# One graph layer on one core: the rows of one tile fetched by SyncE alone, 12 to a chunk, for a tile in every eleventh chunk

## The chip, the core and the metric

The kernel runs on one core of a Trainium2 chip. The metric is the device time of one execution in microseconds. The core has the engines TensorE (PE, with its weight loads shown as PEld), VectorE (DVE), ScalarE (ACT), GpSimd (POOL) and SyncE (SP). SP does no arithmetic; it runs the instructions that start DMA transfers, in order. ACT and POOL have instruction queues of their own from which they too start transfers.

## The reference

There are 6250 nodes with 64 features and 200000 edges with 64 features; the edges are sorted by their destination.

```python
features = x[src]                                        # one row per edge
Y = relu(concat([features, edge_attr], 1) @ M_W.T + M_b) # messages
Z = segment_sum(Y, dst, 6250)                            # added up by destination
H = relu(concat([x, Z], 1) @ U_W.T + U_b)
out = layernorm(x + H)
```

The product with M_W is split in two: `Y_rows = x @ M_W[:, :64].T + M_b` is computed once for each node and stored in DRAM, and for each edge the row `Y_rows[src]` is added to the edge's own product.

## The kernel before

**Chunks and tiles.** The edges are handled in chunks of 1024, eight tiles (0 to 7) of 128 edges: NC = 195 full chunks, numbered c = 0 to 194, and a short one, 195. For chunk c, SP loads the edge features (`load_edges`, L355, 256 KB, four buffers `edges`). PE turns them with four transposes into `p_edges_T` (L1000), ACT copies that to `edges_T` (L545), PE multiplies it into `p_messages` (`add_edges`, L1023), DVE adds the rows of `Y_rows` that lie in `gathered` (`add_rows`, L798), ACT applies the relu (`rectify`, L555), and PE multiplies the messages by a one-hot matrix of the destinations (`sum_window`, L1052), which DVE adds to the result (L814, L817).

**Four ways in which a row of Y_rows reaches `gathered`.** From chunk 5 (X) on:

- Tiles 0 to 5 of each chunk are *gathered* by POOL: one indirect DMA for each tile (L426), six for each chunk, into six buffers.
- Tile 7 of each chunk and tile 6 of most chunks are *picked*: DVE builds a one-hot matrix of the sources (L808), PE multiplies it with the whole of Y in 16 matmuls (`pick`, L1042), and DVE masks and sums the result (L768, L777). The four transposes of the next chunk's edges are laid between the first matmuls of a chunk's first pick.
- Tile 6 of a *row chunk* (before: every tenth, c = 20, 30, ..., 190) is fetched row by row by SP: 128 DMAs of 256 bytes into `row_tile`, whose addresses are registers. SP reads the source numbers from `row_sources` into its registers with one load instruction (`load_rows`, L389) and then starts one DMA for each (L393). It does 13 rows after each `load_edges`, counted back from the tile's end, so that the first of a tile's ten steps has 11 rows. ACT copies the finished tile to `gathered` (`copy_rows`, L562).
- Tile 6 of a *slow chunk* (before: every fourteenth, c = 23, 37, ..., 191) is fetched in the same way by ACT's queue, 10 rows for each chunk in 13 steps (`load_slow`: load L572, DMAs L576; `copy_slow`, L581).

So a chunk that is a row chunk or a slow chunk has one pick, every other one has two; before there are 18 + 13 chunks with one pick and 349 picks.

**What sets the order.** SP's program is one line: `load_edges(c)`, then the row step of c, then `load_edges(c+1)`. `load_edges(c)` waits until chunk c - 4 has been transposed, since there are four buffers; a row step waits, in its tile's first step only, until the tile that used the same `row_tile` has been copied. The edges of the next chunk are therefore started when SP has got through the rows of the one before. On PE the order is `add_edges(c)`, `sum_window(c-1)`, the picks of c + 1 with the transposes of c + 1 between them. Ahead of the chunks PE builds Y and DVE the index tables; after them the update, the layer norm and the store of the result follow.

```python
            for c in range(EDGE_SLOTS, NC + 1):
                load_edges(c)
                if c in row_steps:
                    ...
                    load_rows(*row_steps[c])
```

Of the kernel before, what the change touches and what calls it, by code (L numbers as in the profile page):

```python
# [6 lines left out]
def gnn_residual_layernorm_kernel(  # L7
# [14 lines left out]
    i32 = mybir.dt.int32  # L22
# [4 lines left out]
    P = 128  # L27
    N, D = x.shape
    NE = src.shape[0]
    TILES = 8  # L30
    PAIRS = TILES // 2
    CHUNK = TILES * P
    NC = NE // CHUNK
# [18 lines left out]
    G = 6  # L52
# [19 lines left out]
    UNCODED = TILES - CODED  # L72

    ROWS_TILE = TILES - 2
    ROWS_EVERY = 10
    ROWS_AT_ONCE = 13
    row_chunks = list(range(2 * ROWS_EVERY, NC, ROWS_EVERY))
    row_steps = {row_chunks[t] - s: (t, P - s * ROWS_AT_ONCE - ROWS_AT_ONCE)
                 for t in range(len(row_chunks)) for s in range(-(-P // ROWS_AT_ONCE))}
    assert ROWS_EVERY * ROWS_AT_ONCE >= P  # L80


    SLOW_EVERY = 14
    SLOW_AT_ONCE = 10
    SLOW_STEPS = -(-P // SLOW_AT_ONCE)
    slow_chunks = list(range(2 * SLOW_EVERY - 5, NC, SLOW_EVERY))
    slow_steps = {slow_chunks[t] - 2 - SLOW_STEPS + s: (t, s * SLOW_AT_ONCE, min(P, (s + 1) * SLOW_AT_ONCE))
                  for t in range(len(slow_chunks)) for s in range(SLOW_STEPS)}
    assert SLOW_STEPS + 1 <= SLOW_EVERY
    assert not any(c in row_chunks for c in slow_chunks)  # L90

    def picked_tiles(c):
        if not X <= c < NC:
            return []
        return [TILES - 1] if c in row_chunks + slow_chunks else [TILES - 2, TILES - 1]

    def gathered_tiles(c):
        if c == NC:
            return list(range(TT))
        return [j for j in range(TILES)  # L100
                if j not in picked_tiles(c) and not (c in row_chunks + slow_chunks and j == ROWS_TILE)]

    picks = [(c, j) for c in range(NC + 1) for j in picked_tiles(c)]
    picks_of = {c: [k for k, (d, j) in enumerate(picks) if d == c] for c in range(NC + 3)}
# [1 line left out]
    def gathered_by(c):  # L106
        return 16 * sum(len(gathered_tiles(d)) for d in range(c % G, c + 1, G))
# [9 lines left out]
    def chunk_rows(edge_values):  # L117
        return edge_values[0:NC * CHUNK].rearrange("(c n) -> c n", n=CHUNK)
# [13 lines left out]
    with ctx:  # L132
        def sb(name, shape, dt=fp32):
            return ctx.enter_context(nc.sbuf_tensor(name, shape, dt))
# [4 lines left out]
        Y_rows = nc.dram_tensor("Y_rows", [N, D], fp32, kind="Internal").ap()  # L139
# [3 lines left out]
        def sem(name):  # L143
            return ctx.enter_context(nc.semaphore(name))
# [6 lines left out]
        dst_last = sb("dst_last", [P, TT], i32)  # L151
        gathered = [sb(f"gathered{u}", [P, TILES * D]) for u in range(G)]
        row_sources = sb("row_sources", [len(row_chunks), P], i32)
        slow_sources = sb("slow_sources", [len(slow_chunks), P], i32)
        slow_tile = sb("slow_tile", [P, D])
        row_tile = [sb(f"row_tile{u}", [P, D]) for u in range(2)]
        edges = [sb(f"edges{u}", [P, TILES * D]) for u in range(EDGE_SLOTS)]
        edges_T = [sb(f"edges_T{u}", [P, PAIRS * P]) for u in range(SLOTS)]
# [118 lines left out]
        s_row_sources_loaded = sem("s_row_sources_loaded")  # L277
        s_rows_landed = [sem(f"s_rows_landed{u}") for u in range(2)]
        s_rows_copied = sem("s_rows_copied")
        s_slow_sources_loaded = sem("s_slow_sources_loaded")  # L280
        s_slow_landed = sem("s_slow_landed")
        s_slow_copied = sem("s_slow_copied")
        s_edges_T = sem("s_edges_T")
        s_edges_T_copied = sem("s_edges_T_copied")
        s_x_rows_T = sem("s_x_rows_T")
# [21 lines left out]
        s_Y_stored = sem("s_Y_stored")  # L307
# [16 lines left out]
        stores = sum((min(b1, NFULL) > b0) + (b1 > NFULL) for b0, b1 in groups)  # L324
# [9 lines left out]
        def _(sp):  # L334
# [33 lines left out]
            for g, (b0, b1) in enumerate(groups):  # L368
# [4 lines left out]
                if b1 > NFULL:  # L373
                    sp.dma_start(Y_rows[NFULL * W:N, :], Y[0:NLAST, NFULL, :]).then_inc(s_Y_stored, 16)

            sp.dma_start(slow_sources[:, :],
                         chunk_rows(src)[slow_chunks[0]:NC:SLOW_EVERY, ROWS_TILE:CHUNK:TILES],
                         allow_slow_non_contiguous=True).then_inc(s_slow_sources_loaded, 16)
            sp.dma_start(row_sources[:, :],
                         chunk_rows(src)[row_chunks[0]:NC:ROWS_EVERY, ROWS_TILE:CHUNK:TILES],  # L380
                         allow_slow_non_contiguous=True).then_inc(s_row_sources_loaded, 16)

            def load_rows(t, r0):

                r1, r0 = r0 + ROWS_AT_ONCE, max(r0, 0)
                if t >= 2 and r0 == 0:

                    sp.wait_ge(s_rows_copied, t - 1)
                _, ends = nc.values_load_multi_w_load_instructions(  # L389
                    row_sources[t:t + 1, r0:r1], engines=(mybir.EngineType.SP,), min_val=0, max_val=N - 1,  # L390
                    skip_runtime_bounds_check_because="the ends of edges are nodes")
                for r, end in zip(range(r0, r1), ends):
                    sp.dma_start(row_tile[t % 2][r:r + 1, :], Y_rows[bass.ds(end, 1), :]).then_inc(s_rows_landed[t % 2], 16)  # L393
# [74 lines left out]
        def _(act):  # L468
# [73 lines left out]
            def copy_edges_T(c):  # L542
                pairs = PAIRS if c < NC else TQ
                act.wait_ge(s_edges_T, c + 1)
                nc.scalar.copy(edges_T[c % SLOTS][:, 0:pairs * P], p_edges_T[:, 0:pairs * P]  # L545
                               ).then_inc(s_edges_T_copied, 1)
# [15 lines left out]
                nc.scalar.copy(gathered[c % G][:, ROWS_TILE * D:(ROWS_TILE + 1) * D], row_tile[t % 2][:, :]  # L562
                               ).then_inc(s_rows_copied, 1)

            def load_slow(t, r0, r1):

                if t == 0 and r0 == 0:
                    act.wait_ge(s_slow_sources_loaded, 16)
                    act.wait_ge(s_Y_stored, 16 * stores)
                if t >= 1 and r0 == 0:  # L570
                    act.wait_ge(s_slow_copied, t)
                _, ends = nc.values_load_multi_w_load_instructions(  # L572
                    slow_sources[t:t + 1, r0:r1], engines=(mybir.EngineType.Activation,), min_val=0,
                    max_val=N - 1, skip_runtime_bounds_check_because="the ends of edges are nodes")
                for r, end in zip(range(r0, r1), ends):
                    act.dma_start(slow_tile[r:r + 1, :], Y_rows[bass.ds(end, 1), :]).then_inc(s_slow_landed, 16)  # L576

            def copy_slow(c):
                t = slow_chunks.index(c)
                act.wait_ge(s_slow_landed, 16 * P * (t + 1))  # L580
                nc.scalar.copy(gathered[c % G][:, ROWS_TILE * D:(ROWS_TILE + 1) * D], slow_tile[:, :]  # L581
                               ).then_inc(s_slow_copied, 1)

            x_rows_of = XZ[0:D, 0:NFULL * W].rearrange("d (q two w) -> d q two w", two=2, w=W)
            pairs_T = x_pairs_T[:, 0:NFULL // 2 * W].rearrange("p (q w) -> p q w", w=W)

# [2 lines left out]
            for c in range(NC + 1):  # L589
                if X + SPREADS - 1 <= c + SPREADS < NC:  # L590
                    spread_src(c + SPREADS)
                if c < NC:
                    copy_edges_T(c + 1)
                if c + 1 < X:
                    copy_x_rows_T(c + 1)
                rectify(c)
                if c + 1 in row_chunks:
                    copy_rows(c + 1)
                if c + 1 in slow_chunks:
                    copy_slow(c + 1)  # L600
                if c in slow_steps:
                    load_slow(*slow_steps[c])
                if X < c <= X + 2:
                    two = c - X - 1
                    nc.scalar.copy(x_rows_of[:, :, two, :], pairs_T[two * D:(two + 1) * D, :, :])
                elif c == X + 3:
                    nc.scalar.copy(XZ[0:D, NFULL * W:NW * W],
                                   x_pairs_T[0:D, NFULL // 2 * W:(NFULL // 2 + 1) * W]).then_inc(s_XZ, 1)
# [19 lines left out]
        def _(dve):  # L628
# [152 lines left out]
            def add_rows(c):  # L781

                dve.wait_ge(s_summed, c + 1)
                if c < X:
                    sums = p_messages[c % SLOTS][:, :].rearrange("p (t d) -> p t d", d=D)
                    nc.vector.tensor_tensor(sums, sums, m_bias[:, :, :].to_broadcast([P, TILES, D]),
                                            ALU.add).then_inc(s_rows_added, 1)
                else:
                    cols = (TILES if c < NC else TT) * D
                    dve.wait_ge(s_gathered[c % G], gathered_by(c))  # L790
                    if c in row_chunks:
                        dve.wait_ge(s_rows_copied, row_chunks.index(c) + 1)
                    if c in slow_chunks:
                        dve.wait_ge(s_slow_copied, slow_chunks.index(c) + 1)
                    if picks_of[c]:
                        dve.wait_ge(s_pick_summed, picks_of[c][-1] + 1)
                    sums = p_messages[c % SLOTS][:, 0:cols]
                    nc.vector.tensor_tensor(sums, sums, gathered[c % G][:, 0:cols], ALU.add).then_inc(s_rows_added, 1)  # L798
# [356 lines left out]
```

## Time and profile before

| | before |
|---|---|
| median of 3 runs | 1638.07 us (1637.01 to 1640.62) |
| profiled execution | 1637.45 us |
| its span, first to last instruction | 1635.3 us |
| mean granted TensorE clock | 0.971 |
| busy: PE / DVE / POOL / ACT | 1518.1 / 1230.8 / 1129.5 / 248.2 us |
| row DMAs of SP / of ACT | 2304 / 1664 |
| picks | 349 |

Busy time counts arithmetic and data movement of an engine; loads into registers and the starting of DMAs are not in it, so SP has no line there. They are found in the chain of waits, in the timeline of SP (SPq) and in the list of one line's instructions. A time in such a view is in microseconds from the start of the span, unless it is marked ns.

### The profile page before, as it was taken

Reading aid. Unit: us, or ns where it says so; the run is one execution under the profiler, and the core shown is the slowest. Engines: PE = TensorE matmul, PEld = TensorE weight load, DVE = VectorE, ACT = ScalarE, POOL = GpSimd, SP = SyncE. Lnnn points to the kernel's source line nnn. Section 1 sums busy time; section 2 is a strip of 40 time slices with the busy share of each in tenths; the row PEclk is TensorE's granted clock in tenths of the full one; section 3 lists DMA queues with packets and bytes.
Section 4 is the critical chain, followed back from the end, with each engine's and each line's share of the span. In section 5 each row is a group of like instructions: output and inputs, shape, how many; then the busy total and the mean of one; then the engine's idle time right before and its main releaser. Section 6 shows DMA issues by size and latency. Waiting matters only on the chain.

```text
span 1635.3 us, 41685 instructions
## 1 busy us (share of the span) xinstructions
PE 1518.1 (93%) x11409; PEld 1412.1 (86%) x11409; DVE 1230.8 (75%) x2129; ACT 248.2 (15%) x469; POOL 1129.5 (69%) x1204
## 2 busy tenths in 40 slices
PE   5899999999899999999999998989998989898997
PEld 5899999998798888888888897888897988888986
DVE  6788888787777768777777787777786868686875
ACT  4221111111111111111111111111111111111111
POOL 6777777777777777766767676666676767676722
PEclk9999999999999999999999999999999999999999
DMA  8433333333333333332323323232333323333321
GB/s 183 85 75 75 78 76 79 75 80 74 77 75 75 76 74 73 78 74 70 76 69 74 73 67 79 67 78 68 72 72 74 72 69 75 72 72 73 70 56 41
DMA packets 127615, 123.46 MB, mean 75 GB/s; under 512 B 58392, under 2 KB 83116, under 8 KB 127378
## 3 DMA queue, kind: packets, MB, share of 16 engines
q0 software_dynamic: 37856, 38.82, 13.2%
q1 hardware_dynamic: 57504, 56.78, 12.6%
q10 hardware_dynamic: 32018, 25.14, 6.5%
q8 instruction: 94, 1.54, 0.4%
q14 instruction: 143, 1.17, 0.2%
HBM read 117.23 MB, written 3.40 MB: 74 GB/s over the span
## 4 chain that ended last, share of the span: by engine, by line
SPq 70%; issue 18%; PE 7%; DVE 2%; DMA 2%; ACT 0%; POOL 0%; DVEq 0%
SPq L393 41%; SPq L389 25%; SPq L355 4%; PE p_pick L1042 3%; DMA row_tile<-Y_rows 1%; PE p_messages L1023 1%; PE p_messages L1052 1%; PE p_edges_T L1000 1%; PE p_bc L1059 0%; DMA u_stage<-in_L_gnn_U_W_dram 0%; DVE XZ L735 0%; DMA edges<-in_edge_attr_dram 0%; PE p_messages L957 0%; PE p_edges_T L968 0%; DVE total L884 0%
## 5 line engine op out<-in xcount | busy, mean ns | idle before, releaser
L426 POOL DMA_INDIRECT gathered<-Y_rows,src_all x1140 | 1075.7, 944 | 431.1 <-issue 318.5
L1042 PE MATMUL p_pick<-Y_parts,onehot_src 128*128 128x448 f32 (+1 forms) x5584 | 1168.8, 362 | 0.0
L1042 PEld LDWEIGHTS p_pick<-Y_parts,onehot_src 128*128 128x128 f32 x5584 | 959.4, 194 | 50.0
L768 DVE TENSOR_TENSOR masked<-p_pick,layer_mask 128x448 f32<-128x448 f32 x349 | 217.1, 622 | 320.8 <-PE p_pick L1042 317.9
L808 DVE TENSOR_TENSOR onehot_src<-src_spread,p_dve 128x1024 fp32r<-128x1024 int32 x349 | 410.5, 1214 | 0.0
L545 ACT COPY edges_T<-p_edges_T 128x512 f32<-128x512 f32 x196 | 114.9, 586 | 1272.7 <-PE p_edges_T L1000 1084.0
L1000 PE MATMUL p_edges_T<-ident,edges 128*128 128x128 f32 x782 | 222.3, 288 | 85.8 <-DMA edges<-in_edge_attr_dram 83.3
L1023 PE MATMUL p_messages<-w_edges,edges_T 128*128 128x128 f32 x1564 | 207.5, 276 | 2.5 <-ACT edges_T L545 2.5
L1000 PEld LDWEIGHTS p_edges_T<-ident,edges 128*128 128x128 f32 x782 | 112.2, 144 | 111.3 <-DMA edges<-in_edge_attr_dram 105.8
L1023 PEld LDWEIGHTS p_messages<-w_edges,edges_T 128*128 128x128 f32 x1564 | 202.5, 192 | 4.1 <-issue 2.9
L777 DVE TENSOR_REDUCE gathered<-masked 128x64 f32<-128x448 f32 x349 | 199.3, 608 | 0.0
L750 DVE SCALAR_TENSOR_TENSOR onehot<-p_dve,base,dst_all 128x576 f32<-128x576 f32 x195 | 157.5, 808 | 1.1 <-issue 1.0
L798 DVE TENSOR_TENSOR p_messages<-p_messages,gathered 128x512 f32<-128x512 f32 x191 | 133.3, 698 | 26.8 <-ACT gathered L562 21.1
L1052 PE MATMUL p_messages<-onehot,messages 128*64 128x72 f32 x3126 | 141.6, 233 | 4.2 <-ACT messages L555 4.2
L1052 PEld LDWEIGHTS p_messages<-onehot,messages 128*64 128x64 f32 x3126 | 112.5, 137 | 27.9 <-ACT messages L555 4.4
L555 ACT ACTIVATE messages<-p_messages 128x512 f32<-128x512 f32 x196 | 118.2, 603 | 12.5 <-DVE p_messages L798 7.3
L814 DVE TENSOR_TENSOR XZ<-XZ,p_messages 64x72 f32 x196 | 44.2, 225 | 20.1 <-PE p_messages L1052 13.6
L817 DVE TENSOR_TENSOR XZ<-XZ,p_messages 64x72 f32 x196 | 45.7, 233 | 6.1
L426 POOL DMA_INDIRECT gathered<-in_x_dram,src_first x40 | 38.5, 962 | 16.1 <-issue 11.9
L456 POOL TENSOR_TENSOR Y<-Y,mean 128x512 f32<-128x512 f32 (+1 forms) x7 | 6.5, 935 | 50.3 <-DVE mean L885 50.3
L757 DVE TENSOR_TENSOR layer_mask<-src_layer,p_dve 128x14 f32<-128x14 int32 (+1 forms) x190 | 32.1, 169 | 6.0
L562 ACT COPY gathered<-row_tile 128x64 f32<-128x64 f32 x18 | 4.4, 244 | 56.5 <-DMA row_tile<-Y_rows 56.5
(128 smaller groups left out, 201.2 us busy)
## 6 DMA issues: line engine op xcount, KB each, us to landing
edges<-in_edge_attr_dram SPq DMA_DIRECT2D x195, 256.0 KB
row_tile<-Y_rows SPq DMA_DIRECT2D x2304, 0.2 KB
slow_tile<-Y_rows ACTq DMA_DIRECT2D x1664, 0.2 KB
src_spread<-codes ACTq DMA_DIRECT2D x159, 128.0 KB
gathered<-Y_rows,src_all POOLq DMA_INDIRECT x1140
src_spread<-codes ACTq DMA_DIRECT2D x31, 64.0 KB
Y_rows<-Y SPq DMA_DIRECT2D x6, 256.0 KB
out_dram<-Y SPq DMA_DIRECT2D x6, 256.0 KB
```

The lines of the kernel that those rows point to most:

```text
L389: _, ends = nc.values_load_multi_w_load_instructions(row_sources[t:t + 1, r0:r1], engines=(mybir.EngineType.SP,), min_val=0, max_val=N - 1 ...
L393: sp.dma_start(row_tile[t % 2][r:r + 1, :], Y_rows[bass.ds(end, 1), :]).then_inc(s_rows_landed[t % 2], 16)
L426: nc.gpsimd.indirect_dma_start(out=gathered[c % G][0:parts, j * D:(j + 1) * D], out_offset=None, in_=table, in_offset=bass.IndirectOffsetO ...
L750: nc.vector.scalar_tensor_tensor(out=onehot[c % SLOTS][:, 0:tiles, :], in0=count_b[:, 0:tiles, :], scalar=start, in1=nodes.unsqueeze(2).to ...
L768: nc.vector.tensor_tensor(masked[k % 2][:, :, :], p_pick[k % 2][:, 0:LAYERS * D].rearrange("p (b d) -> p d b", d=D), layer_mask[c % 2][:, ...
L777: nc.vector.tensor_reduce(gathered[c % G][:, j * D:(j + 1) * D], masked[k % 2][:, :, :], AX.X, ALU.add).then_inc(s_pick_summed, 1)
L798: nc.vector.tensor_tensor(sums, sums, gathered[c % G][:, 0:cols], ALU.add).then_inc(s_rows_added, 1)
L808: nc.vector.tensor_tensor(onehot_src[k % SRC_SLOTS][:, :, :], sources.unsqueeze(1).to_broadcast([P, CLASSES, P]), p_class_node.unsqueeze(2 ...
L1000: turned = nc.tensor.transpose(p_edges_T[:, q * P:(q + 1) * P], edges[u][:, q * P:(q + 1) * P], ident[:, :])
L1023: last = nc.tensor.matmul(p_messages[u][:, q * P:(q + 1) * P], edges_T[u][:, q * P:(q + 1) * P], w_edges[:, :], start=(q == 0), stop=(c >= ...
L1042: last = nc.tensor.matmul(p_pick[k % 2][:, 0:blocks * D], onehot_src[k % SRC_SLOTS][:, r, :], Y_parts[:, part, r:NW:CLASSES, :], start=(r ...
L1052: last = nc.tensor.matmul(p_windows[u][j % 2], messages[u][:, j * D:(j + 1) * D], onehot[u][:, j, :], start=(j < 2), stop=(j >= tiles - 2))
```

## The change

`load_slow`, `copy_slow`, their tile `slow_tile`, their table `slow_sources` (and its load at the start) and their semaphores go. SP fetches for a tile in every eleventh chunk (c = 22, 33, ..., 187, 16 row chunks), 12 rows for each chunk counted from the tile's start: ten steps of 12 rows and a last one of 8, in the order of c. The chunks that were slow chunks, and two row chunks fewer, have tile 6 picked: 364 picks.

```diff
-    ROWS_EVERY = 10
-    ROWS_AT_ONCE = 13
+    ROWS_EVERY = 11
+    ROWS_AT_ONCE = 12
     row_chunks = list(range(2 * ROWS_EVERY, NC, ROWS_EVERY))
-    row_steps = {row_chunks[t] - s: (t, P - s * ROWS_AT_ONCE - ROWS_AT_ONCE)
+    LAST_STEP = -(-P // ROWS_AT_ONCE) - 1
+    row_steps = {row_chunks[t] - s: (t, (LAST_STEP - s) * ROWS_AT_ONCE)
                  for t in range(len(row_chunks)) for s in range(-(-P // ROWS_AT_ONCE))}
...
-    SLOW_EVERY = 14
-    SLOW_AT_ONCE = 10
-    SLOW_STEPS = -(-P // SLOW_AT_ONCE)
-    slow_chunks = list(range(2 * SLOW_EVERY - 5, NC, SLOW_EVERY))
...
-        return [TILES - 1] if c in row_chunks + slow_chunks else [TILES - 2, TILES - 1]
+        return [TILES - 1] if c in row_chunks else [TILES - 2, TILES - 1]
...
-            sp.dma_start(slow_sources[:, :],
-                         chunk_rows(src)[slow_chunks[0]:NC:SLOW_EVERY, ROWS_TILE:CHUNK:TILES],
-                         allow_slow_non_contiguous=True).then_inc(s_slow_sources_loaded, 16)
...
-                r1, r0 = r0 + ROWS_AT_ONCE, max(r0, 0)
+                r1 = min(P, r0 + ROWS_AT_ONCE)
...
-            def load_slow(t, r0, r1):
...
-                _, ends = nc.values_load_multi_w_load_instructions(
-                    slow_sources[t:t + 1, r0:r1], engines=(mybir.EngineType.Activation,), min_val=0,
-                    max_val=N - 1, skip_runtime_bounds_check_because="the ends of edges are nodes")
-                for r, end in zip(range(r0, r1), ends):
-                    act.dma_start(slow_tile[r:r + 1, :], Y_rows[bass.ds(end, 1), :]).then_inc(s_slow_landed, 16)
...
-                if c + 1 in slow_chunks:
-                    copy_slow(c + 1)
-                if c in slow_steps:
-                    load_slow(*slow_steps[c])
...
-                    if c in slow_chunks:
-                        dve.wait_ge(s_slow_copied, slow_chunks.index(c) + 1)
```

## Rows read from the trace of the kernel before

**Rows 1.** The page: busy shares, and the chain that ended last by engine and line.
```profile
PE 1518.1 (93%) x11409; PEld 1412.1 (86%) x11409; DVE 1230.8 (75%) x2129; ACT 248.2 (15%) x469; POOL 1129.5 (69%) x1204
SPq 70%; issue 18%; PE 7%; DVE 2%; DMA 2%; ACT 0%; POOL 0%; DVEq 0%
```
**Rows 2.** Waits of PE from 340 us to 1570 us: engine, line, for whom, total us, times, longest.
```profile
PE p_edges_T L1000 <- DMA edges<-in_edge_attr_dram: 82.5, 51, 4.0
```
**Rows 3.** Waits of SP's queue from 80 us to 1570 us.
```profile
SPq L355 <- PE p_edges_T L1000: 9.1, 3, 7.5
```
**Rows 4.** Busy time in four stretches: start:end length, busy us and instructions, clock, DMA.
```profile
62.00:90.00 28.00, 28.00 (x213) 26.47 (x208) 23.48 (x41) 7.92 (x10) 21.29 (x23) 1.00 0.33 75
90.00:340.00 250.00, 249.19 (x1935) 235.15 (x1935) 207.58 (x354) 38.73 (x73) 188.96 (x201) 1.00 0.33 77
340.00:1570.00 1230.00, 1147.31 (x8535) 1066.57 (x8532) 918.14 (x1563) 166.53 (x322) 864.21 (x916) 0.97 0.32 73
```
**Rows 5.** Timeline of PE: first two matmuls of a chunk's picks: start us, us, engine, line, operation.
```profile
62.14 0.68 PE L1042 MATMUL p_pick<-Y_parts,onehot_src 128*128 128x448 f32 x2
...
77.87 0.67 PE L1042 MATMUL p_pick<-Y_parts,onehot_src 128*128 128x448 f32 x2
...
180.14 0.68 PE L1042 MATMUL p_pick<-Y_parts,onehot_src 128*128 128x448 f32 x2
...
185.18 0.68 PE L1042 MATMUL p_pick<-Y_parts,onehot_src 128*128 128x448 f32 x2
...
1592.29 0.68 PE L1042 MATMUL p_pick<-Y_parts,onehot_src 128*128 128x448 f32 x2
```
**Rows 6.** Chain of waits by time: SP's edge loads (L355) and register loads (L389), steps c = 13, 14 and 21.
```profile
97.03 0.37 SPq L355
97.45 1.18 SPq L389
...
104.05 0.36 SPq L355
104.45 2.89 SPq L389
...
112.76 0.36 SPq L355
...
164.31 1.35 SPq L389
```
**Rows 7.** Timeline of SP: two row steps, of 11 and of 13 rows.
```profile
825.32 4.39 SPq L393 DMA_DIRECT2D row_tile<-Y_rows  x11
...
833.27 5.20 SPq L393 DMA_DIRECT2D row_tile<-Y_rows  x13
```
**Rows 8.** Single register loads of ACT (10, 10 and 8 values): count, ns least/median/most, start.
```profile
L572 ACTq TENSOR_LOAD <-slow_sources x1: 2384/2384/2384, 103.7 to 103.7; - x1
...
L572 ACTq TENSOR_LOAD <-slow_sources x1: 1168/1168/1168, 127.3 to 127.3; - x1
...
L572 ACTq TENSOR_LOAD <-slow_sources x1: 727/727/727, 189.4 to 189.4; - x1
```
**Rows 9.** Timeline of POOL: the first gathers from Y_rows.
```profile
56.79 0.94 POOL L426 DMA_INDIRECT gathered<-Y_rows,src_all  x1 [0.30 <-issue]
...
69.28 0.95 POOL L426 DMA_INDIRECT gathered<-Y_rows,src_all  x1 [0.30 <-issue]
```
**Rows 10.** Timeline of all engines: SP starts a chunk's edges, PE transposes them.
```profile
805.49 0.36 SPq L355 DMA_DIRECT2D edges<-in_edge_attr_dram  x1
...
808.29 0.33 PE L1000 MATMUL p_edges_T<-ident,edges 128*128 128x128 f32 x1 [0.34 <-DMA edges<-in_edge_attr_dram]
```
**Rows 11.** Timeline at the end of SP's row steps: a pick after a wait, then edges and the next pick.
```profile
1564.48 0.89 PE L1042 MATMUL p_pick<-Y_parts,onehot_src 128*128 128x384 f32 x2
...
1569.32 1.78 SPq L355 DMA_DIRECT2D edges<-in_edge_attr_dram  x4
...
1570.54 0.67 PE L1042 MATMUL p_pick<-Y_parts,onehot_src 128*128 128x448 f32 x2
```

More of the change, by code:

```diff
@@ L74, in gnn_residual_layernorm_kernel @@
     ROWS_TILE = TILES - 2
-    ROWS_EVERY = 10
-    ROWS_AT_ONCE = 13
+    ROWS_EVERY = 11
+    ROWS_AT_ONCE = 12
     row_chunks = list(range(2 * ROWS_EVERY, NC, ROWS_EVERY))
-    row_steps = {row_chunks[t] - s: (t, P - s * ROWS_AT_ONCE - ROWS_AT_ONCE)
+    LAST_STEP = -(-P // ROWS_AT_ONCE) - 1
+    row_steps = {row_chunks[t] - s: (t, (LAST_STEP - s) * ROWS_AT_ONCE)
                  for t in range(len(row_chunks)) for s in range(-(-P // ROWS_AT_ONCE))}
     assert ROWS_EVERY * ROWS_AT_ONCE >= P
-    SLOW_EVERY = 14
-    SLOW_AT_ONCE = 10
-    SLOW_STEPS = -(-P // SLOW_AT_ONCE)
-    slow_chunks = list(range(2 * SLOW_EVERY - 5, NC, SLOW_EVERY))
[L87 to L90, printed above, removed]
     def picked_tiles(c):
@@ L100, in gathered_tiles @@
         return [j for j in range(TILES)
-                if j not in picked_tiles(c) and not (c in row_chunks + slow_chunks and j == ROWS_TILE)]
+                if j not in picked_tiles(c) and not (c in row_chunks and j == ROWS_TILE)]
     picks = [(c, j) for c in range(NC + 1) for j in picked_tiles(c)]
@@ L153, in gnn_residual_layernorm_kernel @@
         row_sources = sb("row_sources", [len(row_chunks), P], i32)
-        slow_sources = sb("slow_sources", [len(slow_chunks), P], i32)
-        slow_tile = sb("slow_tile", [P, D])
         row_tile = [sb(f"row_tile{u}", [P, D]) for u in range(2)]
@@ L279, in gnn_residual_layernorm_kernel @@
         s_rows_copied = sem("s_rows_copied")
-        s_slow_sources_loaded = sem("s_slow_sources_loaded")
-        s_slow_landed = sem("s_slow_landed")
-        s_slow_copied = sem("s_slow_copied")
         s_edges_T = sem("s_edges_T")
@@ L563, in copy_rows @@
                                ).then_inc(s_rows_copied, 1)
-            def load_slow(t, r0, r1):
[L567 to L571, printed above, removed]
-                _, ends = nc.values_load_multi_w_load_instructions(
-                    slow_sources[t:t + 1, r0:r1], engines=(mybir.EngineType.Activation,), min_val=0,
-                    max_val=N - 1, skip_runtime_bounds_check_because="the ends of edges are nodes")
-                for r, end in zip(range(r0, r1), ends):
-                    act.dma_start(slow_tile[r:r + 1, :], Y_rows[bass.ds(end, 1), :]).then_inc(s_slow_landed, 16)
[L578 to L582, printed above, removed]
             x_rows_of = XZ[0:D, 0:NFULL * W].rearrange("d (q two w) -> d q two w", two=2, w=W)
```

## The prediction, made before the change was run

> **What bounds the kernel now.** The busy shares come first: PE is busy for 1518.1 us, 93% of the span, so it looks like the bound, and the change gives it more to do. The chain of waits on the same page says otherwise: 70% of the chain that ended last is SP's queue, an engine with no busy line at all [rows 1]. To see which is right, split the chunk loop by time. From 62 to 340 us PE is busy for 277.2 of 278 us at a clock of 1.00; from 340 to 1570 us for 1147.3 of 1230 us at 0.97 [rows 4]. What fills the difference is one wait: PE stands for 82.5 us before the transposes, for the edges' DMA [rows 2]. The transfer is not what is slow: at 805.49 us SP starts a chunk's edges and 2.8 us later PE has them [rows 10]. They are started late. SP has hardly a wait of its own in all that time, 9.1 us [rows 3]; it works through row steps without a pause. So PE runs ahead at first, on the buffers that SP had filled by 80 us, uses that lead up by about 340 us, and then goes at SP's pace.
>
> PE's own pace is read where it doesn't wait. From 77.87 to 180.14 us lie 13 chunks with two picks: 102.27 us, 7.867 each. From 180.14 to 185.18 us lies one with a single pick (c = 20): 5.04 us [rows 5]. A pick is therefore worth 2.83 us on PE.
>
> SP's pace: the step of c = 13 takes 7.02 us (97.03 to 104.05), that of c = 14, also 13 rows, 8.71 (104.05 to 112.76) [rows 6]. The DMAs are alike; the load into registers is not, 1.18 against 2.89 us. In each cycle of ten steps the loads at the first row number 0, 24 and 76 are the short ones (1.35 us for 11 values, 1.18 for 13), and the seven at 11, 37, 50, 63, 89, 102 and 115 are long. Four-byte numbers: 0, 24 and 76 are the starts that are multiples of 16 bytes. ACT's loads say the same: they start at multiples of 40 bytes, and alternate between 2.38 us (start 40) and 1.17 us (start 160), 10 values each; eight values from byte 480 take 0.73 us [rows 8]. An aligned start lets most of the values come several at a time. Seven long steps, two short and one of 11 rows make some 82.6 us for ten chunks, 8.26 a chunk, above PE's mean with 31 single picks in 189 chunks, 7.40.
>
> **The change, part by part.** *Rows a chunk, 13 to 12.* A row's DMA takes SP 0.41 us: (5.20 - 4.39) / 2 [rows 7]. *Starting row.* The steps now begin at multiples of 12 rows, 48 bytes: all are aligned. A load of 12 then lies between 0.73 (8 values) and 1.18 us (13 values); I take 1.18 for safety. A step of 12 rows is 7.02 - 0.41 = 6.61 us at most, the last one of 8 rows 6.61 - 4 x 0.41 = 4.97. Eleven steps make 71.1 us, and 1 us on top for the short stalls by which ten steps now take 82.6 us and not the 81.6 of 7 x 8.71 + 2 x 7.02 + 6.6: 72 us. PE needs 10 x 7.867 + 5.04 = 83.7 us for the same eleven chunks. SP falls behind PE's need by nothing and gains 11.6 us in each cycle, until it waits for a free buffer; the edges are then started about three chunks ahead. So the wait of [rows 2] goes whole, and with it the low clock that follows it: in the stretch without waits the clock is 1.00, and after PE's wait at 1564 us a pair of matmuls takes 0.89 us and not 0.60 [rows 4, 11].
>
> *15 more picks* (364 against 349): now on the path, since PE is the bound: 15 x 2.83 = 42.5 us.
>
> *ACT's rows.* The 1664 DMAs and 169 loads take ACT's queue some 6 us a chunk, but beside PE: in the stretch to 340 us PE runs at its own pace with them [rows 4]. Removing them is worth 0 here; if it were not hidden there, the 0.8 us that PE lost in that stretch is the most it could give. *The load of slow_sources* ahead of the loop and *DVE's waits for slow tiles*: 0; PE is not waiting for SP at 62 us, and DVE's wait goes with its chunk. *copy_rows* on ACT: the tile's last rows are started four chunks before it is copied, once SP is ahead; 0.
>
> *Who is late next.* POOL makes 10 gathers in 12.49 us [rows 9], 7.49 us a chunk, 82.4 for eleven: under PE's 83.7 by 1.3. It begins chunk 5 at 56.79 us, and its six buffers let it stay ahead. DVE is busy for 23.5 of 28 us at PE's own pace [rows 4].
>
> *Sum.* The picks of c = 5 start at 62.14 us, those of c = 194 at 1592.29 [rows 5]: 1530.2 us. In between lie 189 chunks, after the change 173 with two picks and 16 with one: 173 x 7.867 + 16 x 5.04 = 1361.0 + 80.6 = 1441.6 us. That is 88.5 less; what lies ahead and behind is not touched. The profiled execution, 1637.45 us, becomes 1548.9, and the median of the runs, 0.6 above it, about 1549.5. The other way round: PE's own time for the old mix is 158 x 7.867 + 31 x 5.04 = 1399 us, so waits and low clock cost 131 (82.5 of it the wait); they go, and 42.5 for picks comes. I predict 1549.
>
> **A rule against it.** The Trainium skill (Runtime: NRT & Kernel Launch, Instruction fetch mechanics) says that a load into registers costs about 200 ns for each register, even in bulk. SP's long loads agree, 2.89 us for 13, 0.22 each; the short ones do not, 1.18 for 13, 0.09 each. By that figure of the Trainium skill a load of 12 would be an estimated 2.4 us, SP's cycle 84.7 us, 1.0 over PE's, 16 in all sixteen cycles, and SP's lead of three chunks would nearly cover that: about 1549 to 1553. The dearer price of the rows is the first rival.
>
> **The rivals.** *The loads stay long* (each value at 0.22 us, as the seven long ones in ten): 12 values 2.67 us, a step 6.61 - 1.18 + 2.67 = 8.10 us, the last 4.97 - 1.18 + 1.78 = 5.57, a cycle with its stalls 87.6, 7.96 a chunk. SP stays the bound: its 16 cycles from c = 12 (the step ahead of 97.03, so about 88 us) end at 1490 with the edges of c = 188; picks follow 1.2 us later [rows 11], six chunks at 7.867 bring the picks of c = 194 to 1538, 54 before the old 1592: 1584 us. For it: most loads of before are long. Against: all 54 aligned loads of SP and ACT's every other one. 6%.
>
> *Single picks give nothing back*: POOL at 7.49 us a chunk, or DVE, holds the chunk with one pick at the pace of the others. 16 x 2.83 = 45 more: 1594 us. For it: POOL is within 2% of PE over a cycle. Against: c = 20 went through in 5.04 us with POOL and DVE as busy as they will be, and POOL has six buffers. 6%.
>
> *Slower: the edges are late by their transfer and not by SP.* Then PE's wait stays however early SP is free, and the 15 picks are added to a PE that has no time to give: 1637 + 42.5 = 1680. It decides if edges that are started three chunks (over 20 us) ahead still land late. For it: the wait is put down to a DMA, and the DMA engines carry gathers, rows and edges at once. Against: 2.8 us from start to use [rows 10], and PE at 1.00 and without this wait in the first 340 us under the same traffic. 3%.
>
> *It does not do what it says* (SP's pace drops, yet something unseen holds the chunks at 8.1 us): no change. 1%.
>
> **Numbers.** The forecast has 84%; its own range is 1543 to 1568: a tenth of a microsecond of new waiting a chunk would be 19 us on top, and the runs of before lie up to 3.6 us apart. For 8 in 10 I widen it a little towards the first two rivals, and below by as much as the hidden terms taken as 0 could give: 1540 to 1575. A measurement of this kernel can tell some 0.2% from no change, 3.3 us: faster 0.95, same 0.02, slower 0.03.
>
> **What would show it.** SP's loads at L389 all near 1 us, 1.2 at most; SP waiting at L355 for PE's transposes in nearly every chunk; PE's wait for edges gone but for a few us and its clock 1.00 through the loop; the picks of c = 194 near 1504 us; the chain of waits on PE at L1042, L1023 and L1052 and no longer on SP. Loads near 2.7 us would prove the first rival; PE waiting for DVE in chunks with one pick the second; edges started long ahead and still awaited the third. A result above 1600 would mean that SP was not what PE waited for.

## The result, and the profile after

The kernel after takes 1547.63 us (four runs, 1547.09 to 1548.11) against 1637.90 before: a ratio of 0.9446, interval 0.943 to 0.9462. The profiled execution took 1547.92 us. Of the run with aligned loads alone (below), one execution of four was slow, 1607.31 us at a granted clock of 0.864, and is left out of its ratio.

The page of the kernel after, its busy shares and the chain that ended last: PE is now busy for 98% of the span, and the chain that was SP's for 70% is PE's for 95% [rows 1].

```profile
PE 1513.7 (98%) x11649; PEld 1427.9 (92%) x11649; DVE 1261.4 (82%) x2174; ACT 244.5 (16%) x454; POOL 1132.5 (73%) x1204
...
PE 95%; POOL 3%; issue 1%; DVE 1%; DMA 0%; ACT 0%; POOLq 0%
PE p_pick L1001 69%; PE p_messages L982 11%; PE p_messages L1011 8%; PE p_edges_T L959 5%; POOL gathered L410 2%; PE p_bc L1018 0%; DMA src_first<-in_src_dram 0%; DVE total L843 0%; DVE Y L840 0%; DVE var L850 0%; DMA gathered<-in_x_dram,src_first 0%; POOL Y L440 0%; PE p_pick L1077 0%; DVE Y L858 0%; PE p_messages L987 0%
```

Busy time by stretch in the kernel after (columns as in [rows 4]: length, then PE, PEld, DVE, ACT, POOL, clock, DMA share, GB/s). PE is busy without a gap at a clock of 1.00, where before it lost 82.7 of 1230 us.

```profile
62.00:90.00 28.00, 28.00 (x208) 26.63 (x207) 23.22 (x39) 8.83 (x10) 21.29 (x23) 1.00 0.36 82
90.00:340.00 250.00, 250.00 (x1927) 236.52 (x1926) 207.12 (x352) 36.21 (x68) 188.99 (x201) 1.00 0.34 78
340.00:1487.00 1147.00, 1147.00 (x8831) 1085.16 (x8829) 953.55 (x1618) 165.75 (x316) 867.23 (x917) 1.00 0.34 79
```

What SP's queue waited for, in the whole span after: 327.5 us in 166 chunks, where the kernel before has 35.8 in 9. From 80 us on it is 288.8 against the 9.1 of [rows 3]. SP now waits for PE and not PE for SP; the list of PE's waits has no wait for edges left.

```profile
SPq L342 <- PE p_edges_T L959: 327.5, 166, 7.5
```

SP's register loads after (line 373: count, ns least/median/most): 0.95 us for the 160 loads of 12, about 0.7 for the 16 of 8. In the kernel before seven of ten were near 2.9, as the step of c = 14 in [rows 6].

```profile
L373 SPq TENSOR_LOAD <-row_sources x176: 691/947/970, 87.5 to 1421.7; - x176
```

Timeline of SP after, one step of 12 rows: the work from 110.64 us is done at 117.02, and 1.49 us pass before the next edges may start.

```profile
110.64 0.36 SPq L342 DMA_DIRECT2D edges<-in_edge_attr_dram  x1
112.16 4.86 SPq L377 DMA_DIRECT2D row_tile<-Y_rows  x12
118.51 0.36 SPq L342 DMA_DIRECT2D edges<-in_edge_attr_dram  x1
```

Timeline of PE after, first matmuls of the picks of c = 5, 22, 23, 24 and 194, as in [rows 5]: 17 chunks with two picks in 133.73 us (7.866 each), the row chunk 22 in 5.04, and 1441.57 us from c = 5 to c = 194.

```profile
61.24 0.68 PE L1001 MATMUL p_pick<-Y_parts,onehot_src 128*128 128x448 f32 x2
...
194.97 0.68 PE L1001 MATMUL p_pick<-Y_parts,onehot_src 128*128 128x448 f32 x2
...
200.01 0.68 PE L1001 MATMUL p_pick<-Y_parts,onehot_src 128*128 128x448 f32 x2
207.87 0.68 PE L1001 MATMUL p_pick<-Y_parts,onehot_src 128*128 128x448 f32 x2
...
1502.81 0.68 PE L1001 MATMUL p_pick<-Y_parts,onehot_src 128*128 128x448 f32 x2
```

### The profile page after: what moved, and what is told of

It is laid out like the page before. It is cut to its first block, busy times and chain, and to the rows that moved or that the text cites. A ratio compares the mean times of both kernels' runs of the same rounds, so it can differ in the third digit from the quotient of the medians.

```text
span 1545.9 us, 36258 instructions
## 1 busy us (share of the span) xinstructions
PE 1513.7 (98%) x11649; PEld 1427.9 (92%) x11649; DVE 1261.4 (82%) x2174; ACT 244.5 (16%) x454; POOL 1132.5 (73%) x1204
## 4 chain that ended last, share of the span: by engine, by line
PE 95%; POOL 3%; issue 1%; DVE 1%; DMA 0%; ACT 0%; POOLq 0%
PE p_pick L1001 69%; PE p_messages L982 11%; PE p_messages L1011 8%; PE p_edges_T L959 5%; POOL gathered L410 2%; PE p_bc L1018 0%; DMA src_first<-in_src_dram 0%; DVE total L843 0%; DVE Y L840 0%; DVE var L850 0%; DMA gathered<-in_x_dram,src_first 0%; POOL Y L440 0%; PE p_pick L1077 0%; DVE Y L858 0%; PE p_messages L987 0%
## 5 line engine op out<-in xcount | busy, mean ns | idle before, releaser
L1001 PE MATMUL p_pick<-Y_parts,onehot_src 128*128 128x384 f32 (+1 forms) x5824 | 1169.8, 354 | 0.0
L1001 PEld LDWEIGHTS p_pick<-Y_parts,onehot_src 128*128 128x128 f32 x5824 | 970.8, 189 | 51.8
L767 DVE TENSOR_TENSOR onehot_src<-src_spread,p_dve 128x1024 fp32r<-128x1024 int32 x364 | 427.5, 1214 | 0.0
L729 DVE TENSOR_TENSOR masked<-p_pick,layer_mask 128x448 f32<-128x448 f32 x364 | 226.3, 622 | 223.5 <-PE p_pick L1001 217.1
L959 PE MATMUL p_edges_T<-ident,edges 128*128 128x128 f32 x782 | 210.7, 273 | 2.4 <-issue 2.4
L738 DVE TENSOR_REDUCE gathered<-masked 128x64 f32<-128x448 f32 x364 | 207.2, 609 | 0.0
L959 PEld LDWEIGHTS p_edges_T<-ident,edges 128*128 128x128 f32 x782 | 108.0, 139 | 6.2 <-issue 2.5
L891 PE MATMUL p_pick<-ident,stage 128*128 128x128 f32 (+1 forms) x32 | 6.7, 376 | 5.5 <-DVE dst_all L622 3.8
```

What stands on the lines that cost most here:

```text
L729: nc.vector.tensor_tensor(masked[k % 2][:, :, :], p_pick[k % 2][:, 0:LAYERS * D].rearrange("p (b d) -> p d b", d=D), layer_mask[c % 2][:, ...
L738: nc.vector.tensor_reduce(gathered[c % G][:, j * D:(j + 1) * D], masked[k % 2][:, :, :], AX.X, ALU.add).then_inc(s_pick_summed, 1)
L767: nc.vector.tensor_tensor(onehot_src[k % SRC_SLOTS][:, :, :], sources.unsqueeze(1).to_broadcast([P, CLASSES, P]), p_class_node.unsqueeze(2 ...
L959: turned = nc.tensor.transpose(p_edges_T[:, q * P:(q + 1) * P], edges[u][:, q * P:(q + 1) * P], ident[:, :])
L1001: last = nc.tensor.matmul(p_pick[k % 2][:, 0:blocks * D], onehot_src[k % SRC_SLOTS][:, r, :], Y_parts[:, part, r:NW:CLASSES, :], start=(r ...
```

## The experiments

The change does three things at once: its loads begin at multiples of 16 bytes, it sends fewer rows a chunk, and it takes ACT's rows away. Each was tried by itself.

### The loads misaligned again, all else as after

```diff
-        row_sources = sb("row_sources", [len(row_chunks), P], i32)
+        row_sources = sb("row_sources", [len(row_chunks), P + 16], i32)
...
-            sp.dma_start(row_sources[:, :],
+            sp.dma_start(row_sources[:, 1:P + 1],
...
-                    row_sources[t:t + 1, r0:r1], engines=(mybir.EngineType.SP,), ...
+                    row_sources[t:t + 1, 1 + r0:1 + r1], engines=(mybir.EngineType.SP,), ...
```

> The kernel after, its table row_sources laid one number (4 bytes) further to the right in a wider tile, so that each of SP's loads of 12 begins off a multiple of 16 bytes; nothing else differs. Theory (the aligned start is what freed SP): a load of 12 goes back to 0.22 us a value, 2.65 us against the 0.947 us measured after; a step of 12 rows becomes 6.38 + 1.70 = 8.08 us, the cycle of eleven about 87.4 against PE's 83.7, SP is the bound again: 1575 to 1585 us, the wait for edges back, clock below 1.00. Rival (12 rows instead of 13, and ACT's rows gone, are what freed SP): within 3 us of 1547.6.

Measured: 1588.53 us, ratio to before 0.9696 (0.968 to 0.9713), 41 us above after. The loads of this kernel at line 373, 2.67 us for 12 values:

```profile
L373 SPq TENSOR_LOAD <-row_sources x176: 1837/2672/2761, 88.5 to 1488.6; - x176
```

Its SP, by the timeline, from the edges that end one tile's steps to those that end the next: 87.51 us for eleven chunks, as worked out, against the 83.7 that PE needs.

```profile
613.71 0.36 SPq L342 DMA_DIRECT2D edges<-in_edge_attr_dram  x1
...
701.22 0.36 SPq L342 DMA_DIRECT2D edges<-in_edge_attr_dram  x1
```

The chain of the same kernel is SP's again:

```profile
SPq 71%; issue 17%; PE 8%; DVE 2%; DMA 1%; ACT 0%; POOL 0%; DVEq 0%
```

Four bytes of offset in a table cost 41 of the 90 us. The other 49 go with the smaller number of rows a chunk: at long loads 87.51 / 11 = 7.96 us a chunk against 8.26 in before, over 176 steps 53 us. This second part is worked out; no run changes the number of rows by itself. Two points of the expectation fell: the time is 3.5 us above its upper end, and the clock did not drop. The waits that came back are short:

```profile
PE p_edges_T L959 <- DMA edges<-in_edge_attr_dram: 22.3, 48, 1.3
```

### The control: the same wider table, shifted by 16 bytes

```diff
...
-            sp.dma_start(row_sources[:, :],
+            sp.dma_start(row_sources[:, 4:P + 4],
...
-                    row_sources[t:t + 1, r0:r1], engines=(mybir.EngineType.SP,), ...
+                    row_sources[t:t + 1, 4 + r0:4 + r1], engines=(mybir.EngineType.SP,), ...
```

> The misaligned run's wider table with the numbers 16 bytes (four numbers) further right instead of 4: each load begins again at a multiple of 16 bytes. Theory (16 bytes are what counts): SP's loads of 12 at 0.95 us, 1547 to 1549 us as after. Rival (any shift of the table, or the wider tile, is what cost time in the misaligned run): near 1588 us.

Measured: 1547.54 us (ratio 0.9455, 0.9439 to 0.947), the time after. Its loads:

```profile
L373 SPq TENSOR_LOAD <-row_sources x176: 697/947/966, 88.5 to 1422.7; - x176
```

So neither the shift nor the wider tile counts, but the start off a multiple of 16 bytes.

### Aligned loads alone, in the kernel before

```diff
-    row_steps = {row_chunks[t] - s: (t, P - s * ROWS_AT_ONCE - ROWS_AT_ONCE)
-                 for t in range(len(row_chunks)) for s in range(-(-P // ROWS_AT_ONCE))}
+    STARTS = [0, 12, 24, 40, 52, 64, 76, 92, 104, 116, P]
+    row_steps = {row_chunks[t] - s: (t, STARTS[9 - s], STARTS[10 - s])
+                 for t in range(len(row_chunks)) for s in range(10)}
...
```

> The kernel before with its ten row steps cut at rows 0, 12, 24, 40, 52, 64, 76, 92, 104, 116 (eight of 12, two of 16 rows), so that every load of SP is aligned; 12.8 rows a chunk, ACT's rows and the 349 picks stay. Theory: a step of 12 is 6.38 us, one of 16 about 8.25, a cycle of ten some 68.5 us with stalls; SP is no bound. PE's own time would be 1399 us from the picks of c = 5 to those of c = 194 (1506 us for the execution), but POOL's 190 x 6 gathers at 1.249 us end at 1481 us, so POOL is the bound: 1517 to 1524 us, POOL never waiting. Rival (fewer rows, or ACT's rows gone, are needed): above 1600. If POOL is not a bound, 1506.

Measured: 1516.35 us, ratio 0.9257 (0.9238 to 0.9275), 0.65 us below the lower end of what was expected. It is 31 us faster than the kernel after, and it sends as many rows as the kernel before. So neither fewer rows nor the end of ACT's rows was needed. The chain that ended last in this kernel:

```profile
POOL 57%; PE 23%; issue 18%; DVE 1%; DMA 1%; ACT 0%; DVEq 0%; POOLq 0%
```

DVE now has a wait that it has neither in the kernel before nor in the one after, for POOL's gathers to land:

```profile
DVE p_messages L798 <- DMA gathered<-Y_rows,src_all: 85.5, 72, 2.4
```

And its POOL by the timeline, at the end of the chunks: gather follows gather at 1.25 us, the last for chunk 194 at 1479.36 us, where 1481 had been worked out for the end of all of them. POOL's pace is the same in the kernel after; what is new here is that DVE waits for it.

```profile
1478.11 0.94 POOL L426 DMA_INDIRECT gathered<-Y_rows,src_all  x1 [0.30 <-issue]
1479.36 0.95 POOL L426 DMA_INDIRECT gathered<-Y_rows,src_all  x1 [0.30 <-issue]
1480.61 0.94 POOL L426 DMA_INDIRECT gathered<-Y_rows,src_last  x1 [0.30 <-issue]
```

### ACT's rows taken away alone

The kernel after with the row steps of before: `ROWS_EVERY = 10`, `ROWS_AT_ONCE = 13`, counted back from the tile's end.

```diff
-    ROWS_EVERY = 11
-    ROWS_AT_ONCE = 12
+    ROWS_EVERY = 10
+    ROWS_AT_ONCE = 13
...
-    row_steps = {row_chunks[t] - s: (t, (LAST_STEP - s) * ROWS_AT_ONCE)
+    row_steps = {row_chunks[t] - s: (t, P - s * ROWS_AT_ONCE - ROWS_AT_ONCE)
...
-                r1 = min(P, r0 + ROWS_AT_ONCE)
+                r1, r0 = r0 + ROWS_AT_ONCE, max(r0, 0)
```

> The kernel before without ACT's rows, tile and table (13 of its single picks become double, 362 picks); SP does 13 rows a chunk for a tile in ten chunks with the loads of before. Theory (SP's pace is all that counts, ACT's rows were hidden): SP's 180 steps still take 1489 us: 1633 to 1640 us. Rival (ACT's rows cost time, by ACT's queue or by their transfers): towards PE's own time, 171 x 7.867 + 18 x 5.04 = 1436 us in place of 1530, that is 1543 us, or part of the way.

Measured: 1639.58 us, ratio 1.0009 (1.0 to 1.0019): no gain from ACT's free queue, and of the 13 added picks, 36.8 us, hardly anything is seen. SP still has the largest part of the chain that ended last, 53%, and PE 28% where it was 7% [rows 1]:

```profile
SPq 53%; PE 28%; issue 14%; DVE 2%; DMA 2%; ACT 0%; POOL 0%; DVEq 0%
```

The picks went into time that PE had lost. Its waits for edges over the whole span, 83.3 us in the kernel before, are 62.6 here, and its mean granted clock is 0.978 and not 0.971:

```profile
PE p_edges_T L959 <- DMA edges<-in_edge_attr_dram: 62.6, 37, 4.0
```

### Half as many row tiles after the change

```diff
-    row_chunks = list(range(2 * ROWS_EVERY, NC, ROWS_EVERY))
+    ROWS_EVERY = 22
+    row_chunks = list(range(ROWS_EVERY, NC, ROWS_EVERY))
```

> The kernel after with a row tile in every 22nd chunk (8 row chunks, 372 picks, steps in every other eleven chunks). Theory (PE is the bound and a pick costs it 2.83 us): 8 x 2.83 = 22.6 us more, 1570 us. Rival (SP or POOL is the bound after the change): SP does half of its rows, POOL the same: 1548 us or less.

Measured: 1570.29 us (ratio 0.9588, 0.9572 to 0.9604): 22.7 us above after for eight more picks, 2.83 each. SP waits for more than half of the span in this kernel, so it isn't SP that adds them:

```profile
SPq L343 <- PE p_edges_T L960: 871.3, 191, 8.9
```

### Sixteen rows a chunk, a tile in nine chunks

```diff
-    ROWS_EVERY = 11
-    ROWS_AT_ONCE = 12
+    ROWS_EVERY = 9
+    ROWS_AT_ONCE = 16
```

> The kernel after with 16 rows a step and a row tile in every ninth chunk (20 row chunks, 360 picks); every load aligned. SP: a step of 16 takes about 8.25 us (1.2 us load, 16 DMAs at 0.41, edges), eight steps and one without rows about 67 us with stalls; PE: 8 x 7.867 + 5.04 = 68.0 us; POOL: 67.4. Theory (PE is still the bound, by a little): 4 x 2.83 = 11 us less than after: 1534 to 1540 us. If 16-row steps make SP the bound again: 1545 or more with the wait for edges back.

Measured: 1536.38 us (ratio 0.9392, 0.9376 to 0.9408), 11.3 below after, as four picks fewer make. SP's loads of 16 and its waits, in this kernel: 1.18 us a load, and 67.9 us of waiting left of the 327.5.

```profile
L373 SPq TENSOR_LOAD <-row_sources x160: 1142/1181/1213, 79.5 to 1432.4; - x160
```

```profile
SPq L342 <- PE p_edges_T L959: 67.9, 27, 7.5
```

### Six gathers taken from POOL, in the kernel with aligned loads alone

In six of the 13 slow chunks ACT's rows now stand for tile 5, which POOL no longer gathers, and tile 6 is picked.

```diff
...
+    slow_five = slow_chunks[1::2]
+    slow_six = slow_chunks[0::2]
+
+    def slow_place(c):
+        return ROWS_TILE - 1 if c in slow_five else ROWS_TILE
...
-        return [TILES - 1] if c in row_chunks + slow_chunks else [TILES - 2, TILES - 1]
+        return [TILES - 1] if c in row_chunks + slow_six else [TILES - 2, TILES - 1]
...
-                if j not in picked_tiles(c) and not (c in row_chunks + slow_chunks and j == ROWS_TILE)]
+                if j not in picked_tiles(c) and not (c in row_chunks and j == ROWS_TILE)
+                and not (c in slow_chunks and j == slow_place(c))]
...
```

> The run with aligned loads only, and in every other slow chunk (6 of 13) ACT's rows replace POOL's gather of tile 5, and tile 6 is picked: 355 picks, 1134 gathers from Y_rows. Theory (POOL was the bound there, PE 12 us behind it): POOL loses 6 x 1.249 = 7.5 us, PE gains 6 x 2.83 = 17 and comes level with it: 1507 to 1513 us. Rival (PE was the bound there): 1516 + 17 = 1533 us.

Measured: 1524.13 us (ratio 0.9311, 0.9296 to 0.9327), between the two. The expectation of the theory was added up wrongly: PE's own time for the 349 picks had been worked out as 1506 us, and 17 more make 1523, not 1507 to 1513. With that sum the theory stands: the time is PE's own, and the rival's 1533 isn't it. POOL is gone from the chain of this kernel; six gathers of 1140 fewer, and 17 us more work for PE, put it behind PE:

```profile
PE 96%; DVE 3%; DMA 0%; issue 0%; ACT 0%; POOL 0%; DVEq 0%; SPq 0%; ACTq 0%
```

So POOL's pace lay some 10 us over PE's in the run with aligned loads (1516 against 1506), and the exchange, 2.83 us of PE for 1.25 of POOL, was too large at six. The fastest version found is the one with aligned loads alone.

## Why the prediction was right, step by step

**SP was the bound.** Right. Aligning its loads and nothing else takes 121.5 us off; taking ACT's rows away and nothing else takes off none.

**The aligned start.** Right, and shown by the pair of shifts: 4 bytes 1588.5 us, 16 bytes 1547.5. The load of 12 was costed at its upper bound, 1.18 us, and measured 0.95; SP waits for PE in the kernel after, so nothing hung on it. The rival of long loads had the mechanism that the first shift brings back: 1584 us worked out, 1588.5 measured.

**The register rule.** The Trainium skill (Runtime: NRT & Kernel Launch, Instruction fetch mechanics) gives some 200 ns for each register, of loads that the runtime injects. The traces of this kernel's own loads agree off 16 bytes, 2.67 us for 12 or 0.22 each; at aligned starts they do not: 0.95 us for 12 and 1.18 for 16, four more for 0.23 us.

**15 more picks at 2.83 us.** Right: 42.5 us of the gain is given back here, and the run with half the row tiles measures 22.7 us for 8. By the same price the kernel after gave away 31 us that the aligned loads alone keep: its 15 picks, 42.5 us, less the some 10 by which POOL's pace there lies over PE's.

**PE's sum.** From the first picks to the last 1441.6 us were worked out and 1441.57 came. The profiled execution was to take 1548.9 us and took 1547.92; 0.9 of that 1.0 us lies ahead of the loop, whose first picks start at 61.24 us and not at 62.14.

**ACT's rows at nothing.** Right: taken away alone, they bring nothing (1639.6 against 1637.9 us). That run is bound by SP, which could hide a gain on PE; the run with six gathers less is bound by PE, keeps ACT's 1664 row DMAs, and takes 1524.1 us against 1523 worked out with nothing for them.

**POOL late next.** Right in the order, 82.4 against PE's 83.7 us; it became the bound as soon as PE was given less.

**The split of what PE lost.** The prediction put 82.5 of the 131 us down to waiting and the rest to low clock. The total went, as forecast, but the rest is not all clock. The misaligned run lost 41 us with 22.3 us of PE's waits on record and the clock at 1.00 through the loop, so a wait in the records is less than what it costs: in its trace 83 chunks take longer than PE's own pace, each by some 0.2 us more than the wait recorded in it, 17 us together. The clock has a bound on record. A mean of 0.971 over 1635.3 us before stands for 47.4 us at full clock that were not granted, 0.995 over 1545.9 us after for 7.7, so at most some 40 us of the 131 are clock. With 60 such chunks in the kernel before, at the same 0.2 us, an estimate is 82.5 us of waits on record, 12 beyond them and some 36 of clock. No run was made to part them.

## What to carry to other kernels

When the busiest engine is at 93%, look where its last 7% is spent, and by whose queue: here the bound was an engine without a busy line, and its time was in instructions that the busy shares don't count. Sort one line's instructions by duration; where the same instruction falls into two groups, look for what differs in its operands before cutting the work. And when one bound goes, work out the pace of every engine that is left: the cheapest undoing of the bound (aligned loads) beat the one that paid for it with the next bound's time (picks on PE).

## What the runs showed of the hardware

A load of numbers from SBUF into the registers of SP took 0.22 us a number when it started off a multiple of 16 bytes (2.67 us for 12). From such a multiple it took about 0.7 us for 8, 0.95 for 12 and 1.18 for 16, some 0.06 us for each number more. Numbers beyond the last whole group of four cost the single price again: 1.18 us for 13, and 1.35 for 11, more than for 12 [rows 6]. ACT's loads show the same, 0.73 us for 8 and 1.17 for 10 from multiples of 16 bytes, and for ACT an offset of 8 bytes is no better than one of 4 for SP: 2.38 us for 10 numbers from byte 40 [rows 8].

PE's clock kept 1.00 through waits of up to 1.3 us in the misaligned run, in the stretch from 340 to 1480 us:

```profile
340.00:1480.00 1140.00, 1118.07 (x8468) 1035.38 (x8467) 916.67 (x1554) 160.34 (x303) 836.61 (x887) 1.00 0.33 76
```

In the kernel before, with waits of up to 4.0 us and 82.5 us of them in all, it was 0.97 on the mean [rows 2, 4]. After the wait of [rows 11] it stood at 0.50, the lower level of 1.2 GHz:

```profile
1564.70:1567.90 3.20, 3.20 (x13) 2.91 (x12) 0.86 (x1) 0.58 (x2) 2.55 (x3) 0.50 0.11 20
```
